# Transposes moved from DMA to TensorE, and a reordered attention, in a transformer layer on eight cores

## The diff under test

- All transposes become TensorE transposes against an identity, sixteen 128x128 blocks for a row tile of 2048 columns. They go through PSUM banks 0 to 3 in the first part, and banks 6 and 7 later; ScalarE copies them to SBUF, and in the first part VectorE takes half. The output projection and the feed-forward part keep six PSUM banks instead of eight.
- Keys and queries are projected one head ahead. The first part projects head 0 alone, and head 14 has fills too.
- The norm matmuls of a head stand in units 7 to 10, 13, 14, 16 and 17, and the weight thresholds are formed eight units earlier.
- The four output weight blocks are loaded in four pieces each, one after each store of heads 12, 13 and 14, and the last block during head 14.
- Quantized weight tiles use four buffers instead of two.

```diff
-QZ_FROM = 5 * NU + 14
+TOT_AT = 5 * NU + 3
+QZ_FROM = TOT_AT + 3
 QZ_SLOTS = 14 * NU - QZ_FROM
 QZ_TAIL = NT
 QZ_MAIN = NWU - QZ_TAIL
 Q1_AT = (6, 8, 10, 12)
+Q1_PUT = ((0, 3), (1, 1), (1, 3), (2, 1))
+NORM_AT = (7, 8, 9, 10, 13, 14, 16, 17)
...
-    return 2 * r + h if h < 2 else 8 + 4 * (h - 2) + r
+    return 4 * h + r
...
-    if hd >= 14:
+    if hd >= 15:
...
+    with nc.psum_tensor("psT", [128, 8192], BF16) as tr_handle:
+        PST = tr_handle
+    TRB = [PST[:, i * 1024:(i + 1) * 1024].rearrange("p (c f) -> p c f", f=128) for i in range(8)]
...
+    def ffn_bank(gu):
+        return BANK[(4 * NT + gu) % 6]
...
-                        in_=tq[u % 2][:]).then_inc(qz_spilled[u % 2], 16)
+                        in_=tq[u % 4][:]).then_inc(qz_spilled[u % 4], 16)
...
-        def q1_transpose(n):
-            b, t = divmod(n, 4)
-            e.wait_ge(q1_done, n + 1)
-            if b >= 1:
-                e.wait_ge(up_mm, 32 * b)
-            e.dma_start_transpose(
-                out=q1fm[:].rearrange("p (c s) -> p c s", s=512)[:, :, t * 128:(t + 1) * 128],
-                in_=q1st[:].rearrange("p (c f) -> p c f", f=128)).then_inc(q1_tr, 16)
...
+        def wo_load(r, k):
+            e.dma_start(out=wo[r][:, k * 2048:(k + 1) * 2048],
+                        in_=wol[r, :, k * 2048:(k + 1) * 2048]).then_inc(wo_ld[r], 16)
...
-                e.dma_start(out=wo[0][:], in_=wol[0]).then_inc(wo_ld[0], 16)
                 e.wait_ge(pv_mm, 12 * NU)
-                e.dma_start(out=wo[1][:], in_=wol[1]).then_inc(wo_ld[1], 16)
-            if hd == 14:
-                e.wait_ge(q_mm, 4 * H)
-                e.dma_start(out=wo[2][:], in_=wol[2]).then_inc(wo_ld[2], 16)
-                e.dma_start(out=wo[3][:], in_=wol[3]).then_inc(wo_ld[3], 16)
-                e.dma_start(out=bo_b[:], in_=bo_in.partition_broadcast(128)).then_inc(bo_ld, 16)
-                xr_load(0)
-                xr_load(1)
             for qb in range(4):
+                if hd == 14 and qb == 3:
+                    e.wait_ge(q_mm, 4 * H)
+                    for k in range(4):
+                        wo_load(3, k)
+                    e.dma_start(out=bo_b[:], in_=bo_in.partition_broadcast(128)).then_inc(bo_ld, 16)
                 o_store(4 * hd + qb)
+                if 12 <= hd < 15:
+                    wo_load(hd - 12, qb)
                 if hd == H - 1 and qb < 2:
                     ob_load(qb)
+                    xr_load(qb)
...
+        def qk0_out(tb):
+            q_out(0, tb, BANK[7])
+            e.wait_ge(k_evac, tb + 1)
+            square(2 * tb, kh[0], tb)
+            e.drain()
+            square(2 * tb + 1, qh[0], tb)
+
+        ln1(0)
         for i in range(4):
-            ln1(i)
-        for tb in range(4):
-            for j in range(4):
-                if tb < 3:
-                    ln1(4 * tb + 4 + j)
-                v_out(0, 4 * tb + j, BANK[j])
-            if tb >= 1:
-                for n in range(4):
-                    norm_reduce(4 * (tb - 1) + n, n // 2, 4 * (n % 2) + tb - 1, BANK[4 + n])
-            for h in range(2):
-                q_out(h, tb, BANK[5 + 2 * h])
-            for h in range(2):
-                e.wait_ge(k_evac, kq_index(h, tb) + 1)
-                square(4 * tb + 2 * h, kh[h], tb)
-                if h == 0:
-                    e.drain()
-                square(4 * tb + 2 * h + 1, qh[h], tb)
-        for n in range(4):
-            norm_reduce(12 + n, n // 2, 4 * (n % 2) + 3, BANK[4 + n])
+            ln1(i + 1)
+            y1_out(i)
+        qk0_out(0)
+        for t in range(NT):
+            if t + 4 < NT:
+                y1_out(t + 4)
+            if t + 5 < NT:
+                ln1(t + 5)
+            v_out(0, t, BANK[4 + t % 2])
+            if t % 4 == 1:
+                for n in range(2):
+                    norm_reduce(2 * (t // 4) + n, 0, 4 * n + t // 4, BANK[6 + n])
+            if t % 4 == 3 and t + 1 < NT:
+                qk0_out(t // 4 + 1)
...
+                if hd + 1 < H and i - 1 in NORM_AT:
+                    n = NORM_AT.index(i - 1)
+                    norm_reduce(norm_index(hd + 1, n), hd + 1, n, o_bank(hq + 1))
+                    if n == 7:
+                        cap_of(hd + 1)
...
+                if hd + 1 < H and i + 1 in NORM_AT:
+                    n = NORM_AT.index(i + 1)
                     if n < 4:
-                        e.wait_ge(k_evac, kq_index(hd + 2, n) + 1)
-                        square(norm_index(hd, n), kh[(hd + 2) % 3], n)
+                        e.wait_ge(k_evac, kq_index(hd + 1, n) + 1)
+                        square(norm_index(hd + 1, n), kh[(hd + 1) % 2], n)
                     else:
                         e.drain()
-                        square(norm_index(hd, n), qh[(hd + 2) % 3], n - 4)
+                        square(norm_index(hd + 1, n), qh[(hd + 1) % 2], n - 4)
...
+        def tr_out(job, dst, half, t):
+            e.wait_ge(tr_mm, job + 1)
+            e.activation(out=dst[:].rearrange("p (c s) -> p c s", s=512)[:, 8 * half:8 * half + 8, t * 128:(t + 1) * 128],
+                         in_=TRB[6 + job % 2], func=ACT.Identity, bias=0.0, scale=1.0).then_inc(tr_evac, 1)
+
+        def q1_out(n):
+            for k in range(2):
+                tr_out(q1_job(n, k), q1fm, k, n % 4)
+
+        def q2_out(n, hf):
+            for k in range(2):
+                tr_out(q2_job(n, hf, k), q2fm[hf], k, n % 4)
...
+        def y1_transposes(t):
+            e.wait_ge(ln1_applied, t + 1)
+            if t >= 2:
+                e.wait_ge(y1_lo, t - 1)
+            for c in range(DC):
+                if t >= 2 and c == 8:
+                    e.wait_ge(y1_hi, t - 1)
+                mm = e.transpose(out=TRB[2 * (t % 2) + c // 8][:, c % 8, :], in_=y1t[t % 4][:, c * 128:(c + 1) * 128],
+                                 identity=ident[:])
+                if c % 8 == 7:
+                    mm.then_inc(y1_mm, 1)
+
+        def kq0(tb):
+            e.wait_ge(y1_lo, 4 * tb + 4)
+            e.wait_ge(y1_hi, 4 * tb + 4)
+            if tb == 0:
+                e.wait_ge(wk_ld[0], 16)
+            else:
+                e.wait_ge(norm_max, 2 * tb - 1)
+            kq_chain(wk[0], 0, tb, BANK[6], 0, DC, k_mm)
+            if tb == 0:
+                e.wait_ge(wq_ld[0], 16)
+            else:
+                e.wait_ge(norm_max, 2 * tb)
+            kq_chain(wq[0], 0, tb, BANK[7], 0, DC, q_mm)
+
+        e.wait_ge(const_done, 1)
+        for t in range(4):
+            y1_transposes(t)
+        kq0(0)
+        for t in range(NT):
+            if t + 4 < NT:
+                y1_transposes(t + 4)
+            e.wait_ge(y1_lo, t + 1)
+            e.wait_ge(y1_hi, t + 1)
+            if t >= 2:
+                e.wait_ge(v_evac, t - 1)
+            v_chain(0, t, BANK[4 + t % 2], 0, DC)
+            if t % 4 == 1:
+                for n in range(2):
+                    norm(2 * (t // 4) + n, BANK[6 + n])
+            if t % 4 == 3 and t + 1 < NT:
+                kq0(t // 4 + 1)
...
-                if i >= 12 and hd < 14:
-                    n = i - 12
-                    if n == 0:
+                if hd + 1 < H and i in NORM_AT:
+                    n = NORM_AT.index(i)
+                    if n % 4 == 0:
                         e.wait_ge(o_evac, hq)
                     else:
-                        e.wait_ge(norm_max, norm_index(hd, n - 1) + 1)
-                    norm(norm_index(hd, n), o_bank(hq + 1))
-                if g == QZ_FROM - 3:
+                        e.wait_ge(norm_max, norm_index(hd + 1, n - 1) + 1)
+                    norm(norm_index(hd + 1, n), o_bank(hq + 1))
+                if g == TOT_AT:
                     e.wait_ge(tot_done, 1)
+                    e.wait_ge(o_evac, hq)
                     e.matmul(o_bank(hq + 1)[:, 0:2], ones_f[:], tot_s[:], start=True, stop=True).then_inc(tot_mm, 1)
+
+        def transpose_8(job, src, k):
+            if job >= 2:
+                e.wait_ge(tr_evac, job - 1)
+            for c in range(8):
+                mm = e.transpose(out=TRB[6 + job % 2][:, c, :], in_=src[:, (8 * k + c) * 128:(8 * k + c + 1) * 128],
+                                 identity=ident[:])
+            mm.then_inc(tr_mm, 1)
+
+        def q1_transposes(n):
+            e.wait_ge(q1_done, n + 1)
+            for k in range(2):
+                transpose_8(q1_job(n, k), q1st, k)
+
+        def q2_transposes(n, hf):
+            e.wait_ge(q2_done[hf], n + 1)
+            for k in range(2):
+                transpose_8(q2_job(n, hf, k), qt[n % 2][hf], k)
...
+            if i - 1 in Q1_AT:
+                if i - 1 == Q1_AT[0]:
+                    e.wait_ge(sum_read, 4 * H)
+                q1_transposes(Q1_AT.index(i - 1))
...
+                if j >= 6 and t >= 2:
+                    q2_transposes(4 * b + t - 2, j - 6)
             for r in range(4):
                 for t in range(4):
                     gu = 48 * b + 32 + 4 * r + t
@@ -1089,14 +1178,20 @@
```

(186 more changed lines are left out.)

72 lines of the change are left out of this document (34 added, 38 removed).

## What the kernel has to compute

```
x = L0_attn_X                                 # (8, 2048, 2048) f32
# attention: 16 heads of 128, causal
y = layernorm(x)
Q = (y @ Wq.T + bq) / 128**0.25 ; K likewise ; V = y @ Wv.T + bv
a = softmax(causal(Q @ K.T)) @ V
x = x + layernorm(a @ Wo.T + bo)
# feed-forward: 2048 -> 4096 -> 2048, rows quantized to 8 bits, weights to -1, 0, 1
h = act_quant(layernorm(x)) @ weight_quant(w_up).T
h = square(relu(h))
o = act_quant(h) @ weight_quant(w_down).T
x = x + layernorm(o)
```

## Where the time went without the edit

| | |
|---|---|
| time before, median of 3 runs | 2415.54 us (2413.65 to 2420.53) |
| time of the profiled execution | 2421.56 us |
| its span on the slowest core (core 5) | 2419.9 us |
| spans of the eight cores | 2392.0 to 2419.9 us |
| mean granted TensorE clock of the cores | 0.984 to 0.990 |
| TensorE matmul busy | 2205.2 us, 91% |
| one weight load of TensorE (mean, L1094) | 98 ns |
| VectorE, ScalarE, GpSimd busy | 1296.2, 673.5, 162.2 us |
| DMA, all transfers | 381.58 MB, 158 GB/s |

### Profiler output for the unedited kernel

The page is one execution under the profiler, slowest core; times in us unless marked ns, Lnnn a source line. Parts: engine busy times, 40 slices in busy tenths (PEclk is TensorE's granted clock), DMA queues, the critical chain, the costliest instruction groups (busy, mean ns, idle before and its releaser), DMA issues.

```text
span 2419.9 us, 30376 instructions; the slowest of 8 cores (2392.0 to 2419.9 us)
## 1 busy us (share of the span) xinstructions
PE 2205.2 (91%) x10242; PEld 988.8 (41%) x10242; DVE 1296.2 (54%) x1997; ACT 673.5 (28%) x897; POOL 162.2 (7%) x292
## 2 busy tenths in 40 slices
PE   0999999989999989896879999999999999999998
PEld 0344444434444344342324444444444444444443
DVE  2446666643566556663633699546516641853423
ACT  2424343334333333432453212111111101110111
POOL 1000000000001000000000001110000000000000
PEclk9999999999999999998999999999999999999999
DMA  9957776683454755557582775649626842944361
GB/s 200 252 114 189 208 217 202 200 221 86 123 150 133 165 145 152 144 133 173 151 185 101 219 201 174 187 104 176 178 82 140 173 164 80 186 127 140 91 170 70
DMA packets 232484, 381.58 MB, mean 158 GB/s; under 512 B 144880, under 2 KB 161296, under 8 KB 225040
## 3 DMA queue, kind: packets, MB, share of 16 engines
q1 hardware_dynamic: 197632, 234.92, 37.0%
q0 software_dynamic: 34704, 144.74, 23.6%
HBM read 329.27 MB, written 50.33 MB: 157 GB/s over the span
## 4 chain that ended last, share of the span: by engine, by line
PE 70%; DMA 8%; DVE 8%; DVEq 5%; issue 4%; SPq 2%; ACT 2%; ACTq 0%; POOL 0%; POOLq 0%
PE psB L893 14%; PE psA L1079 9%; PE psB L1094 9%; PE psA L1094 9%; PE psB L1079 9%; PE psB L902 5%; DMA t_sp<-tq 3%; PE psA L946 3%; PE psA L1049 3%; PE psB L974 3%; PE psB L977 2%; PE psB L1049 2%; DMA wbuf<-wffl 2%; SPq L294 2%; DVEq L558 2%
## 5 line engine op out<-in xcount | busy, mean ns | idle before, releaser
L810 ACT ACTIVATE pt<-psA,negC 128x1024 bf16<-128x1024 f32 (+1 forms) x320 | 314.1, 984 | 534.7 <-PE psA L946 529.5
L893 PE MATMUL psB<-y_fm,wq 128*128 128x512 bf16 x1024 | 242.9, 386 | 38.7 <-DVE qh L525 34.3
L893 PE MATMUL psB<-y_fm,wk 128*128 128x512 bf16 x1024 | 238.9, 382 | 9.7 <-DVE nrm L536 5.9
L1094 PE MATMUL psA<-wst,q2fm 128*128 128x512 fp8e4 x1024 | 224.2, 381 | 3.1 <-DMA q2fm<-qt 3.1
L1079 PE MATMUL psA<-wst,q1fm 128*128 128x512 fp8e4 x1024 | 223.6, 379 | 2.3 <-DMA wst<-t_sp 2.3
L1079 PE MATMUL psB<-wst,q1fm 128*128 128x512 fp8e4 x1024 | 223.6, 379 | 0.0
L1094 PE MATMUL psB<-wst,q2fm 128*128 128x512 fp8e4 x1024 | 222.3, 379 | 0.0
L974 PE MATMUL psB<-pt,ones_bf 128*128 128x512 bf16 (+3 forms) x640 | 173.4, 353 | 42.0 <-DVE nrm L536 15.6
L561 DVE SCALAR_TENSOR_TENSOR tq<-wbuf,th_w,wq_n 128x1024 fp8e4<-128x1024 f32 x128 | 164.3, 1284 | 73.6 <-DMA t_sp<-tq 56.1
L902 PE MATMUL psB<-wv,y_fm 128*128 128x512 bf16 x768 | 181.3, 379 | 4.0 <-DVE qh L525 3.8
L977 PE MATMUL psB<-pt,vg 128*128 128x512 bf16 (+3 forms) x640 | 173.2, 353 | 0.0
(11 more groups left out here) (112 smaller groups left out, 2129.5 us busy)
## 6 DMA issues: line engine op xcount, KB each, us to landing
wbuf<-wffl SPq DMA_DIRECT2D x256, 512.0 KB, 4.9
wst<-t_sp POOLq DMA_DIRECT2D x128, 512.0 KB, 5.0
xt<-x SPq DMA_DIRECT2D x16, 1024.0 KB, 6.4
t_sp<-tq SPq DMA_DIRECT2D x128, 128.0 KB, 2.9
xr<-x POOLq DMA_DIRECT2D x16, 1024.0 KB, 8.6
out<-hb SPq DMA_DIRECT2D x16, 1024.0 KB, 3.9
wv<-wvl POOLq DMA_DIRECT2D x16, 512.0 KB, 20.4
wk<-wkl POOLq DMA_DIRECT2D x16, 512.0 KB, 7.9
```

Source lines behind the costliest of these rows:

```text
L810: e.activation(out=p_t[g % 3][:, 0:w], in_=S2[g % 2][:, 0:w], func=ACT.Exp, bias=negC[:, hd:hd + 1], scale=1.0).then_inc(exp_done, 1)
L893: mm = e.matmul(bank, w[:, c * 128:(c + 1) * 128], y1_fm[:, c * S + r * 512:c * S + (r + 1) * 512], start=(c == 0), stop=(c == DC - 1))
L1094: mm = e.matmul(BANK[gu % 8], q2fm[c // 16][:, (c % 16) * 512 + t * 128:(c % 16) * 512 + (t + 1) * 128], wslice(si, c % 8), start=(c == 0) ...
```

## On the chip

Slower: a run takes 1.1% more time than it did.

The changed kernel takes 2443.8 us (median of 4), against 2415.98 us before: the ratio is 1.0112, 95% interval 1.0092 to 1.0132. It is slower by 1.1%, and the predicted range ended at 2425.

The account below looks back on a forecast made before the run. TensorE was taken to bound the kernel, busy for 2205 of 2420 us. From 2415 us, 128 of gaps went off, 79 of work and 25 of waits came on: 2391 us, range 2345 to 2425.

Parts of the forecast that it names:

- 128 us of gaps saved: Whole kernel: sum of the TensorE gaps expected to go, including about 8 us from less low granted clock.
- 104 us of new work and waits: Whole kernel: 79 us of added transposes outside existing waits, plus 25 us of new waits behind the attention.
- The cost of a transpose: 1024 block transposes, 768 after the attention: 85 ns each, between 60 and 105; 87 us, about 8 inside existing waits.
- 25 us of the first wait: First part: first chain waits 54.9 us for a transposed tile; four normalised tiles ready near 30 us, about 25 us back.
- 50 us for norms: Attention: norm matmuls wait 44.8 us for squares, 15.6 for maxima; spread over units with fills, some 50 us goes.
- 30 for query evictions: Attention: 34.3 us wait behind stores queued after output weights; four buffers and 1 MB pieces remove about 30 us.
- 8 for the clock: Less starvation of TensorE avoids stretches of low granted clock: about 8 us saved.
- 15 for head 14: Attention: projections of head 15 now fill head 14, where TensorE starved; about 15 us saved.
- 20 us from TensorE reaching the transposes about 5 us too early, four times: Output projection: quantized tile ready after 18.6 us, TensorE there after 13.8; some 5 us, four times, 20 us added.
- 5 us together for such things: Feed-forward part's small waits and late pieces of the last output weights: 5 us added.
- The strongest way to the slower side: Transposes cost 105 ns and wait for evictions, stores behind late loads starve head 15: about 2435 us; slower given 0.15.

## Review

### Why the prediction was wrong

I forecast 2391 us, between 2345 and 2425, from 128 us of gaps saved against 104 us of new work and waits; measured were 2443.8 us, ratio 1.0112 (1.0092 to 1.0132).

**The main cause of the slowdown: transposes moved from DMA engines with room to spare (busy share 0.54) onto the engine that had no gaps.** In the feed-forward part TensorE was already busy for 886 of 889 us. The 704 block transposes put there made it 40 us longer (886.5 to 926.7 us, medians over the cores). The other 64 stand in the output projection, where TensorE also had to wait for the tiles, and that stage grew by 32 us. With the transposes of quantized row tiles put back on DMA, and nothing else, the feed-forward part took 887.4 us, the output projection 228.0 instead of 254.4, and the kernel 2401.25 us, ratio 0.9895 (0.9817 to 0.9973) to the kernel before. The cost of a transpose I foresaw and overrated: I took 85 ns, it is 40.2 us / 704 = 57 ns. The weight load of 98 ns does not come on top: sixteen of them took 1.09 us beside sixteen transposes that took 1.06. The Trainium skill, "TensorE: Matmul & The Clock Gate", section "Wait — 56ns, not 53.3ns?", gives 55.6 ns from start to start for a matmul of 128 columns at the full clock; the trace agrees, with 16 transposes in 0.89 us. The Trainium skill's "VectorE: DVE Perf Modes", section "Rules for kernel authors", advises TensorE for a 128x128 transpose if PSUM as the destination is OK. Here the measurement decides otherwise: in the feed-forward part, on DMA the transposes cost TensorE 2.5 us of waits, on TensorE 39 us.

**The step that failed first: the first part.** I took back 25 us of the first wait and put no new wait into this part. The projections of head 1, 28 us, left it for attention, and some 22 us of transposes came in by my figure, so from 184 us it should have come to about 153 or less. It went only to 178.8. The first projection started at 42.5 us, after four transposed tiles, where the first chain before had started at 54.9: 12 us were won there, not 25. And I looked only at the start. Each later row tile went through a round of transposes, eviction, statistics and scaling in which the normalisation is one tile ahead, and that round is longer than the work TensorE has to fill it, 9.0 against 4.5 us where I followed it. Of 57.3 us of waits for normalised tiles, 27.9 us in nine pieces came behind the first projection, and the mean granted clock was 0.91. With the normalisation three tiles ahead, and nothing else changed, the part took 152.4 us at a clock of 1.00 although its first projection started at 52.8 us, and the kernel took 2424.81 us. Here four buffers per tile did not make a pipeline four deep; the order of the programs of VectorE and ScalarE set the depth.

**The attention: the waits named did go, but new ones were put at nothing.** By my terms (50 us for norms, 30 for query evictions, 8 for the clock, 15 for head 14, less the 28 us moved in) it should have lost about 75 us; it lost 43. Those for squares fell from 44.8 to 3.5 us and those for maxima from 15.6 to 9.7, together 47 of my 50; those for query evictions fell from 34.3 to 5.3, 29 of my 30. The clock gave more than I had put: with 28 us of matmuls added, TensorE's busy time in attention rose only from 979 to 989 us on the slowest cores, so about 17 us came from there. Against this stand waits that I had put at nothing: masked probabilities, up from 15.5 to 32.5 us, and value evictions, 6.7 us. These sums account for the stage within 2 us, so the 15 us of head 14 do not appear as a saving of their own; in the last two heads TensorE's waits fell only from 25 to 17 us, part of which is in the other terms. With the squares back in the unit of their norm matmul, the stage rose again from 1062.8 to 1103.6 us and the wait for squares to 52.0, while the wait for masked probabilities stayed at 29.8. VectorE's program now has other work ahead of the masks, and that may be what delays them; the early squares explain less than 3 us of it, and the rest was not separated. That the wait for query evictions left by the four buffers and the smaller weight pieces is what the old chain of waits suggests: just before the wait of 20.8 us that ended at 1128.54 stood a store of a quantized tile that took 34 us to land, while the output weights were loading.

```profile
1087.18 34.14 DMA t_sp<-tq
```

The four buffers and the smaller pieces were not tried apart.

**The output projection: mechanism right, size short.** I forecast 20 us from TensorE reaching the transposes about 5 us too early, four times. The waits are 20.7 us, 5.2 the longest. Two things came on top. The pauses lowered the granted clock, to a mean of 0.96 for the stage: with the transposes one row tile later it took 228.9 us instead of 254.4, and of these 25.5 us some 8 are the clock, as TensorE's busy time fell from 233.3 to 225.1 us for the same work. And with the transposes on DMA and six banks in place the stage took 228.0 us against 222.7 before, with 4.7 us of waits for VectorE's evictions; the missing two banks are the likely reason, which was not tried apart. I had given this stage and the feed-forward part 5 us together for such things.

**The sum.** Against my terms the first part came out some 30 us worse, the attention some 30 worse and the output projection some 5, while the transposes behind attention came out some 20 us cheaper: close to 50 us, of the 53 between 2391 and 2443.8. The overrated transposes hid part of the other two errors by luck. The strongest way to the slower side, as I put it, gave 2435 us, near the measured time, but by the wrong mechanism: it needed transposes of 105 ns and a starved head 15. They took 57 ns, and in the last 150 us of attention TensorE waited for 17.

### What to carry to other kernels

Before work moves from one unit to another, read each stage by itself: where the receiving engine is busy for 99% of a stage, the moved work is added to the time in full, and what it frees (here the DMA share fell from 0.54 to 0.30) is worth nothing unless something waited for it. When a wait is taken away, write down the whole round that produces the next tile, with each engine's order of instructions, and compare its length with what the waiting engine has to do meanwhile; more buffers alone did not shorten it here. A small operation that feeds the bound engine, such as a square before a norm, belongs one unit ahead of its use. The repairs found here, row-tile transposes on DMA and a normalisation three tiles ahead, were each measured alone; together they were not run.

### What the runs showed of the hardware

The pauses cost more than their length. In the output projection, where TensorE waited for a quantized tile for 5.2 us, the sixteen 128x128 transposes behind the pause took 1.87 us instead of 1.06, and the 32 matmuls behind them 9.06 us instead of 7.07; the stage's mean granted clock of 0.96 is a mix of the full level, 2.4 GHz, and half of it. The four pauses, 20.7 us together, cost some 8 us more in this way. In the first part, nine pauses of 0.7 to 4.9 us behind the first projection went with a mean granted clock of 0.91 (core 2); with the normalisation three tiles ahead the clock was 1.00 (core 5), and TensorE was busy there for 105.6 us instead of the 115.9 of the same core and the same work with one tile ahead. The Trainium skill, "TensorE: Matmul & The Clock Gate", section "Wait — 56ns, not 53.3ns?", gives 107 ns for a matmul of 128 columns at the lower level and 55.6 at the upper, a difference of 51; the difference of the two groups of transposes, 0.81 us / 16 = 51 ns, agrees. In the feed-forward part of the changed kernel, with no pause over 0.5 us in it, all eight cores took 926.6 or 926.7 us.
